# Residual summed in PSUM by TensorE at two stage boundaries, and another order of the first weight loads of the slot tiles

## The diff under test

In the last two attention layers TensorE adds x to the PSUM banks, by one matmul with the identity for each half (y_residual), in places where filler matmuls stood; the statistics are read from PSUM (stats_y), and ScalarE copies the sum from PSUM to x (close_act), which the normalisation waits for. In latent attention y_start stands behind the transposes. In the slot tiles a tile's load is split in gate and up (load_up) and down (load_down): tile 1's gate and up weights are requested first, then, when the first gather has landed, tile 2's gate and up weights, then both tiles' down weights.

```diff
--- before.py
+++ after.py
@@ -367,11 +367,15 @@
         def half(k):
             return range(2 * k, 2 * k + 2)
 
-        def ln_dve_stats(dve, n, k):
+        def y_of(t):
+
+            return ps[:, 6 + t // 2, (t % 2) * D:(t % 2 + 1) * D]
+
+        def ln_dve_stats(dve, n, k, summed=False):
 
             c = Count(LNS * (2 * n + k))
             for t in half(k):
-                last = nc.vector.bn_stats(stats[:, t, :], x[:, t, :])
+                last = nc.vector.bn_stats(stats[:, t, :], y_of(t) if summed else x[:, t, :])
             last.then_inc(ln_step, 1)
             dve.wait_ge(ln_step, c.up())
             for t in half(k):
@@ -383,6 +387,8 @@
         def ln_dve_norm(dve, n):
             for k in range(2):
                 dve.wait_ge(ln_pow, 2 * n + k + 1)
+                if n in IN_PSUM:
+                    dve.wait_ge(x_ready, 2 * (n - 1) + k + 1)
                 for t in half(k):
                     last = nc.vector.tensor_scalar(xn[:, t, :], x[:, t, :], mv[:, t, 0:1], rstd[:, t:t + 1], ALU.subtract, ALU.mult)
                 last.then_inc(ln_xn, 1)
@@ -460,6 +466,26 @@
             for t in range(NT):
                 last = y_tile(t, o(t), w, first, final)
             return last
+
+
+        IN_PSUM = (4, 5)
+
+        def y_residual(k):
+
+            nc.tensor.matmul(ps[:, 6 + k, :], ident[:], flat(x[:, 2 * k:2 * k + 2, :]), start=False, stop=False, skip_group_check=True)
+
+        def stats_y(dve, n, whole):
+
+            for k in range(2):
+                dve.wait_ge(*((y_done, n + 1) if k == 0 else whole))
+                ln_dve_stats(dve, n + 1, k, True)
+
+        def close_act(act, n):
+
+
+            for k in range(2):
+                act.wait_ge(ln_step, LNS * (2 * (n + 1) + k) + 1)
+                nc.scalar.activation(flat(x[:, 2 * k:2 * k + 2, :]), ps[:, 6 + k, :], ACT.Copy).then_inc(x_ready, 1)
 
         def close_y(dve, n, whole):
 
@@ -1798,7 +1824,9 @@
                     some(values_x, 2 * n + 1, 1)
                 some(out_x, 2 * n, 0)
                 if n == -2:
-                    busy(pe, 4, 10)
+                    for k in range(2):
+                        y_residual(k)
+                    busy(pe, 4, 2)
                 some(turn_x, 2 * n + 4, 0)
                 if within(2 * n + 2):
                     mix_ctx(pe, n + 1, 1)
@@ -1922,6 +1950,7 @@
 
             for n in range(-3, H // 2):
                 pair_step(n)
+            close_act(act, 3)
 
         def l1x_dve(dve):
             ln_dve_norm(dve, 3)
@@ -2043,7 +2072,7 @@
             dve.wait_ge(l1["placed"], 2)
             for n in range(-2, H // 2):
                 pair_step(n)
-            close_y(dve, 3, (b_used, NX + H))
+            stats_y(dve, 3, (b_used, NX + H))
 
 
 
@@ -2136,9 +2165,9 @@
         def l1a_pe(pe):
             l1a_tables(pe)
             busy(pe, 3, 2)
+            ln_pe(pe, 4, idle=(3, 0, 2, 2))
             pe.wait_ge(x_ready, 8)
             y_start(R_PB)
-            ln_pe(pe, 4, idle=(3, 0, 2, 2))
             pe.wait_ge(la["wl"], 3)
             l1a_keys(pe)
             l1a_project(pe, 0, 0, (0,))
@@ -2151,7 +2180,7 @@
             for t in range(NT):
                 last = nc.tensor.transpose(ps[:, 3, t * HD:(t + 1) * HD], lt[:, t * P:(t + 1) * P], ident[:])
             last.then_inc(la["lt"], 1)
-            busy(pe, 2, 4)
+            y_residual(0)
             pe.wait_ge(la["lte"], 2)
             pe.wait_ge(la["km"], 3)
             for j in range(STEPS):
@@ -2164,7 +2193,8 @@
                     for a in range(2):
                         l1a_out(pe, j - 2, j % 2, a)
                 if j == 0:
-                    busy(pe, 2, 6)
+                    y_residual(1)
+                    busy(pe, 2, 2)
                 if j == STEPS - 1:
                     l1a_out(pe, j - 1, 0, 0)
                     busy(pe, 2, 3)
@@ -2246,6 +2276,7 @@
                 turned(j)
             hi_part(act, "b", 0, NA + STEPS - 1, L1A)
             outs(STEPS - 1, 1)
+            close_act(act, 4)
 
         def masked_of(j):
             return st if j not in MASK_PE else ps[:, 3, :]
@@ -2317,7 +2348,7 @@
                     if j:
                         outs(j - 1, (j - 1) % 2)
             outs(STEPS - 1, 1)
-            close_y(dve, 4, (b_used, NA + H // 2))
+            stats_y(dve, 4, (b_used, NA + H // 2))
 
 
 
@@ -2332,11 +2363,18 @@
             by_row = w_l1f.rearrange("k p m -> (k p) m")
 
             def load_tile(r, slot, first, half, row):
+                load_up(r, slot, first, half, row)
+                load_down(r, slot, first, half, row)
+
+            def load_up(r, slot, first, half, row):
                 chunks = w_l1f[bass.ds(first, FULL)].rearrange("k p m -> p k m")
                 sp.dma_start(tw[:, slot, 0:FULL, 0:4 * P], chunks[:, :, 0:4 * P]).then_inc(tile_loaded[r], 16)
                 for g in range(2):
                     units = w_l1f[bass.ds(half, 1), :, 2 * P * g:2 * P * (g + 1)].rearrange("a p (c m) -> (a p) c m", c=C2)[:, :, bass.ds(row, P // 2)]
                     sp.dma_start(tw[:, slot, FULL, 0:2 * P].rearrange("p (c g m) -> p g c m", c=C2, g=2)[:, g], units).then_inc(tile_loaded[r], 16)
+
+            def load_down(r, slot, first, half, row):
+                chunks = w_l1f[bass.ds(first, FULL)].rearrange("k p m -> p k m")
                 sp.dma_start(tw[:, slot, 0:FULL, 4 * P:6 * P], chunks[:, :, 4 * P:6 * P]).then_inc(down_loaded[r], 16)
                 at = nc.s_assert_within(half * P + row, 0, 4 * CH1 * P - P, skip_runtime_bounds_check_because="the shared chunk's rows from its middle at most")
 
@@ -2355,18 +2393,28 @@
                     sp.dma_start(xn_d[first:first + 2 * P].rearrange("(t p) d -> p t d", p=P), xn[:, 2 * k:2 * k + 2, :]).then_inc(xn_stored, 16)
             sp.wait_ge(rows_set, WV + 16)
             sp.wait_ge(mo["expert"], mo_at("expert", 1))
-            for m in range(1, TILES):
-                r = m % RAWS
+            def where(m):
                 e = sp.value_load(expert_of[0:1, m:m + 1], min_val=0, max_val=E1 - 1)
-                if m >= RAWS:
-                    sp.wait_ge(mo["up"], mo_at("up", m - RAWS + 1))
-                    sp.wait_ge(mo["dw_lo"], mo_at("dw_lo", m - RAWS + 1))
                 pair = e // 2
                 odd = nc.s_assert_within(e - 2 * pair, 0, 1, skip_runtime_bounds_check_because="the lowest bit of e")
                 first = nc.s_assert_within(pair * CH1 + odd * CHUNKS, 0, 4 * CH1 - FULL, skip_runtime_bounds_check_because="four pairs of CH1 chunks")
                 half = nc.s_assert_within(pair * CH1 + FULL, 0, 4 * CH1 - CHUNKS, skip_runtime_bounds_check_because="the chunk that a pair shares")
                 row = nc.s_assert_within(odd * (P // 2), 0, P // 2, skip_runtime_bounds_check_because="half a chunk")
-                load_tile(r, slot_of_tile(m), first, half, row)
+                return m % RAWS, slot_of_tile(m), first, half, row
+
+
+            second, third = where(1), where(2)
+            load_up(*second)
+            sp.wait_ge(gather_landed[0], 16)
+            load_up(*third)
+            load_down(*second)
+            load_down(*third)
+            for m in range(3, TILES):
+                r = m % RAWS
+                if m >= RAWS:
+                    sp.wait_ge(mo["up"], mo_at("up", m - RAWS + 1))
+                    sp.wait_ge(mo["dw_lo"], mo_at("dw_lo", m - RAWS + 1))
+                load_tile(*where(m))
             for r in range(2):
                 sp.wait_ge(rows_out[r], 16 * ((PLACED + 1 - r) // 2))
             for k in range(2):
```

## The computation

```python
x = x + _L0_xattn_ref(_layernorm(x), ctx_2048, ...)
x = x + _L0_attn_ref(_layernorm(x), ...)
x = x + _L0_ffn_ref(_layernorm(x), ...)
x = x + _L1_xattn_ref(_layernorm(x), ctx_2048, ...)   # ends in: return out @ o_w + o_b
x = x + _L1_attn_ref(_layernorm(x), ...)              # ends in: return y @ W_proj + b_proj
x = x + _L1_ffn_ref(_layernorm(x), ...)

def _layernorm(x, axis=-1, eps=1e-05):
    m = jnp.mean(x, axis=axis, keepdims=True)
    v = jnp.var(x, axis=axis, keepdims=True)
    return (x - m) / jnp.sqrt(v + eps)

# _L1_ffn_ref: each token goes to its top 2 of 8 experts
for e in range(NUM_EXPERTS):
    h = jax.nn.silu(x @ w1[e].T) * (x @ w3[e].T)
    out = out + combine[:, e:e + 1] * (h @ w2[e].T)
```

## Where the time went without the edit

| what | value |
|---|---|
| time, median of 3 runs (lowest to highest) | 792.55 us (789.72 to 794.78) |
| time of the profiled execution, its span | 789.43 us, 787.6 us |
| busy: PE, DVE, ACT, POOL | 92%, 72%, 52%, 30% of the span |
| chain that ended last: PE, DVE, issue, ACT, DMA | 56%, 18%, 11%, 6%, 3% |
| end of cross-attention: first addition to x, last krot | 546.71 us, 561.19 us |
| end of latent attention: first addition to x | 653.30 us |
| up matmuls of tiles 1, 2, 3 begin | 677.91, 685.33, 692.49 us |
| SyncE's requests for the gate and up weights of tiles 3 and 14 | 681.43, 761.68 us |

### Its profile

The page is one execution under the profiler, slowest core; times in us unless marked ns, Lnnn a source line. Parts: engine busy times, 40 slices in busy tenths (PEclk is TensorE's granted clock), DMA queues, the critical chain, the costliest instruction groups (busy, mean ns, idle before and its releaser), DMA issues.

```text
span 787.6 us, 15787 instructions
## 1 busy us (share of the span) xinstructions
PE 727.2 (92%) x5914; PEld 576.8 (73%) x5914; DVE 569.0 (72%) x903; ACT 409.1 (52%) x890; POOL 235.7 (30%) x286
## 2 busy tenths in 40 slices
PE   8889998899999988989998799998979998999997
PEld 6633333678888867877876589986758886899997
DVE  6999997578888856787989566654568856766654
ACT  2878888335444434534454666664235552344442
POOL 3032111413233225442457022222134320322211
PEclk8955555799999999999999999999889999999999
DMA  6099999202221122311122011112011163999994
GB/s 196 27 153 169 174 170 180 68 14 75 81 62 42 34 61 82 99 49 46 47 61 61 7 37 32 54 28 87 14 42 43 40 213 130 335 344 341 343 339 150
DMA packets 131210, 89.24 MB, mean 113 GB/s; under 512 B 80225, under 2 KB 114273, under 8 KB 131138
## 3 DMA queue, kind: packets, MB, share of 16 engines
q1 hardware_dynamic: 129842, 84.74, 40.6%
q0 software_dynamic: 1296, 3.54, 1.4%
HBM read 65.05 MB, written 6.42 MB: 91 GB/s over the span
## 4 chain that ended last, share of the span: by engine, by line
PE 56%; DVE 18%; issue 11%; ACT 6%; POOL 4%; DMA 3%; SPq 1%; DVEq 1%; POOLq 0%; ACTq 0%
PE ps L205 10%; PE ps L207 9%; PE ps L206 9%; PE ps L2454 8%; PE ps L1722 4%; DVE x L1489 2%; PE ps L2104 2%; PE ps L1702 2%; POOL nb L874 2%; DVE qrot L2277 2%; PE ps L1192 2%; PE ps L1203 1%; ACT soft L2238 1%; PE ps L687 1%; DVE hh L1479 1%
## 5 line engine op out<-in xcount | busy, mean ns | idle before, releaser
L337 POOL TENSOR_TENSOR wa_lo<-raw,wa_hi 128x256 fp32r<-128x256 f32 (+1 forms) x76 | 86.8, 1147 | 188.2 <-ACT wa_hi L326 187.8
L337 POOL TENSOR_TENSOR wb_lo<-raw,wb_hi 128x256 fp32r<-128x256 f32 (+1 forms) x68 | 61.3, 906 | 128.3 <-ACT wb_hi L326 128.3
L967 ACT ACTIVATE kres<-ps,nb,qs 128x1024 int16<-128x1024 f32 x64 | 76.9, 1203 | 16.9 <-POOL nb L874 12.3
L1096 DVE TENSOR_REDUCE nm<-ps 128x1 f32<-128x1024 f32 x64 | 77.3, 1221 | 7.4 <-PE ps L803 5.6
L803 PE MATMUL ps<-qkt 48*128 48x512 bf16 x128 | 64.4, 605 | 6.7 <-ACT kres L967 5.8
L205 PE MATMUL ps<-xt_hi,wa_hi 128*128 128x512 f32 (+1 forms) x168 | 68.8, 409 | 1.6 <-DVE soft L1347 0.9
L2454 PE MATMUL ps<-xgt,tw 128*128 128x128 f32 x600 | 69.7, 275 | 0.5 <-ACT xgt L2550 0.5
L2454 PEld LDWEIGHTS ps<-xgt,tw 128*128 128x128 f32 x600 | 68.3, 192 | 0.8 <-ACT xgt L2550 0.7
L206 PE MATMUL ps<-xt_lo,wa_hi 128*128 128x512 f32 (+1 forms) x168 | 64.9, 386 | 0.0
L207 PE MATMUL ps<-xt_hi,wa_lo 128*128 128x512 f32 (+1 forms) x168 | 64.8, 386 | 0.0
L205 PE MATMUL ps<-wb_hi,ot_hi 128*128 128x256 f32 x192 | 57.1, 297 | 1.6 <-DVE ot_lo L2282 0.9
(11 more groups left out here) (441 smaller groups left out, 1886.5 us busy)
## 6 DMA issues: line engine op xcount, KB each, us to landing
tw<-w_l1f SPq DMA_DIRECT2D x15, 1280.0 KB, 7.7
tw<-w_l1f SPq DMA_DIRECT2D x15, 640.0 KB, 8.2
raw<-w_l0a SPq DMA_DIRECT2D x16, 256.0 KB, 2.9
raw<-w_l1p SPq DMA_DIRECT2D x32, 128.0 KB, 2.1
raw<-w_l1x SPq DMA_DIRECT2D x32, 128.0 KB, 2.1
raw<-w_l1a SPq DMA_DIRECT2D x16, 256.0 KB, 2.6
tw<-w_l1f SPq DMA_DIRECT2D x60, 64.0 KB, 7.7
raw<-w_l0f SPq DMA_DIRECT2D x12, 256.0 KB, 2.7
```

Source lines behind the costliest of these rows:

```text
L337: last = nc.gpsimd.tensor_tensor(split_lo, src, split_hi.bitcast(F32), ALU.subtract)
L967: nc.scalar.activation(ei[:, n % RING, :], slot(n), ACT.Exp, bias=nb[:, n % 3:n % 3 + 1], scale=qs[:, col:col + 1], accum_out=sums[:, u, k ...
L1096: nc.vector.tensor_reduce(nm[:, n % 3:n % 3 + 1], slot(n), AX.X, ALU.max, negate=True).then_inc(x0["nm"], 1)
```

## On the chip

The edit cost 0.78% of the run time.

| what | before | after |
|---|---|---|
| median of 17 runs each (lowest to highest) | 789.72 us (783.78 to 794.78) | 795.37 us (792.56 to 800.35) |
| ratio after to before, 95% interval | | 1.0078 (1.0059 to 1.0097) |
| profiled execution, its span | 789.43, 787.6 us | 792.56, 790.8 us |
| busy PE, DVE, ACT, POOL | 92, 72, 52, 30% | 92, 72, 52, 30% |

The change costs 0.78%; times the 789.72 us of before that is 6.2 us (4.7 to 7.7). The two profiles stand only 3.2 us apart in span, because stretches ahead of the slot tiles, some of them ahead of any changed code, differ from profile to profile; so the stages are compared by durations between fixed instructions. The marks are the last ot_lo instruction of each attention layer (VectorE's low part of the attention output), and first_at, the VectorE instruction behind which the requests for tile 1 follow.

What follows compares the result with a forecast made beforehand. The prediction took the kernel as a relay of TensorE, VectorE and ScalarE at stage boundaries, with TensorE and weight loads nearly full in the slot tiles. +0.6 - 0.2 + 0.5 gave about +0.9 us, so 793.4 us; range 790 to 797.

Steps and rivals of the forecast that it cites:

- End of cross-attention: Boundary of cross-attention and latent attention: y_start behind the transposes starts TensorE's work later, near 549.9, costing about 0.6 us.
- End of latent attention: Boundary to the slot tiles: VectorE gains about 1.2 us, ScalarE's copies delay table load and split; 0.2 us gained.
- VectorE's gain: Boundary of latent attention and slot tiles: VectorE again gains about 1.2 us.
- Slot tiles: TensorE's 1.2 us wait before the first gather goes, but tile 1's late split loses it and adds 0.5 us.
- the late split: Slot tiles: ScalarE's split of tile 1's down weights would run near 683 to 684.4, where it ran at 678.88.
- Residual matmuls in place of fillers: Both attention boundaries: the fillers left out and the residual matmuls cost TensorE the same.
- The way to the other side: ScalarE's late split blocks nothing and y_start fits a TensorE wait: -1.2 -1.2 -1.2, 789.0 us, still within 1%.
- The gain that the change does bring: Slot tiles: first gather takes about 4.5 us instead of 6.62, so TensorE's 1.2 us wait before it goes.

## Afterwards

### Why the prediction was right in direction and short in size

The main cause of the measured outcome is where tile 1's down weights stand in the queue. The change requests them behind tile 2's gate and up weights and behind a wait for the first gather; ScalarE, which must split them into high and low parts before it can do the gate of tile 1 and copy the tokens of tile 2, then waited 8.16 us instead of 0.20, TensorE waited 4.54 us, and its next 40 matmuls, at half clock for most of their time, took 7.24 us instead of 4.63. With only the order of loads changed the kernel was 7.6 us slower (four runs, interval 4.9 to 10.3), with only the residual part 0.6 us faster (2.9 faster to 1.7 slower), and with tile 1's down weights requested right behind its gate and up weights, all else as changed, 1.2 us slower (0.8 faster to 3.2 slower).

The forecast was 0.9 us slower, as a sum of three terms, with a range of 790 to 797 us and 94% for a move within 1%. Measured were 795.37 us and 0.78%, about 6.2 us over the 789.72 us of the kernel before. That 795.37 us lies inside the range is in part luck: the forecast started from 792.55 us, the median of three runs, 2.8 us above the median of seventeen. From 789.72 us the same range would end near 794.2 us. The loss itself is seven times the forecast one.

Two marks are used below: ot_lo, the last low part of the attention output that VectorE computes in an attention layer, and first_at, the VectorE instruction ahead of the requests for tile 1's weights.

- *End of cross-attention, forecast +0.6 us because y_start, behind the transposes, would start TensorE's work later.* In size this held, at like clock. From the last ot_lo of cross-attention to the last addition for the next layer's rotated keys (krot) it takes 13.57 us in the kernel with the old boundary and full clock (the one with the order alone) and 14.11 to 14.14 us in all six profiles with the new boundary: about +0.55 us. The profile of the kernel before says 16.30 us, since its granted clock was 0.79 from 546 to 562 us; compared with that profile alone the change seems to gain 2.2 us. The reason given holds for most of it: at like clock TensorE starts y_start and the transposes 4.93 instead of 4.43 us after ot_lo. Not forecast was that the product for the keys then waits 0.22 us for the low part of the transposed input, which follows ScalarE's work; it begins 9.15 instead of 8.57 us after ot_lo.
- *End of latent attention, forecast -0.2 us.* From the last ot_lo to first_at it measured -0.07 us (15.43 against 15.49 and 15.50 us). VectorE's gain is spent as forecast: the copies, the table load (1.28 us) and the split (1.47 us) stand in a row on ScalarE. Not forecast: in two of the six profiles with the new boundary the clock was 0.83 from 655 to 665 us and the stretch took 16.6 us.
- *Slot tiles, forecast +0.5 us.* This is the step that missed, in size and not in kind. The forecast named the late split, the gate and the token copy behind it, and the wait of TensorE. It had the split run about 17.3 us after first_at; it ran 20.4 us after. Two things were missed. The gather was taken for 4.5 us and took 5.5, from 668.01 to 673.5, and all that SyncE requests behind it waits with it. And the down weights stand behind 1,408 KB of tile 2: from the gather's landing to theirs the forecast left 7.7 us, but these 2,176 KB took 9.9 us from their first request (673.91) to the split (683.84). The kernel before shows the like, 10.4 us from its first request for tile 1's 2,176 KB (668.47) to the split (678.88). With the down weights requested ahead of tile 2's, behind the same wait, the split ran 16.5 us after first_at, near what was forecast. The term then became 3.6 us at the start of tile 2's up matmuls.
- *The time behind tile 2's start, not in the sum.* The delay was priced as it stands at that start. But tile 3's up matmuls began 6.1 us later, 2.6 us more, and the first store of the output 5.5 us later. TensorE came out of its wait at half clock, and the 40 matmuls took 2.6 us longer; that the two are equal is chance. With the wait for the gather taken away tile 2's up matmuls began at the same place (22.96 and 22.99 us after first_at) but ran at full clock, and tile 3's began 1.5 us earlier than in the changed kernel: by this pair of profiles 1.5 us of the 2.6 is the clock, and the other 1.1 us is mostly a wait for VectorE's low part of tile 1's product, which stands behind the late split of the down weights. With 20 filler matmuls in the wait the granted clock stayed at 1.00, the matmuls took 4.73 us, tile 3's start came 1.1 us and the first store 0.6 us earlier, and the kernel was 3.0 us slower than before (0.7 to 5.3) instead of 6.2; the two intervals overlap. The Trainium skill ("TensorE: Matmul & The Clock Gate", What's actually happening) says that "the default state is throttled, and activity releases the throttle"; this pair of runs agrees: 1.00 with matmuls in the wait, 0.64 over the 7.24 us without.
- *Residual matmuls in place of fillers, forecast neutral.* No run changed this alone. The kernel with the whole residual part and the old order of loads was 0.6 us faster (2.9 faster to 1.7 slower), which leaves room for no cost and for one of a microsecond.
- *The way to the other side* (ScalarE's late split blocks nothing, 789.0 us) did not happen. The Trainium skill ("PSUM — Partial Sum Buffer", Engine vs sequencer instructions) calls the queues of ScalarE, VectorE and GpSimd strictly first in, first out. The trace agrees: tile 1's gate had its input when its up matmuls ended near 679.6 and ran at 685.23, right behind the split.

The gain that the change does bring was forecast at 1.2 us and is there: tile 1's up matmuls begin 11.06 instead of 12.18 us after first_at. It is 1.1 us against a delay of 4.5.

The pause of the queue is a second, smaller cost. With tile 1's down weights requested first behind the gather wait the kernel was 2.9 us slower (1.2 to 4.7): the split waited 4.19 us and then TensorE 2.05 us, by the program for tile 2's gate and up weights. But a pause is not needed for the loss: without the gather wait and with the down weights still behind tile 2's gate and up weights it was 4.5 us slower (2.1 to 6.9), and they came as late, 20.4 us after first_at.

### What to carry to other kernels

When loads share one queue, order them by when the consumer that blocks others needs them, not by which engine is the bottleneck: the down weights were used by TensorE last, but an in-order ScalarE had to handle them before it could release TensorE. To price a wait on TensorE, add what the clock takes after it, less what TensorE would then have waited for anyway: here 1.5 us of 2.6. A filler can give back only the clock's part (0.6 to 1.1 us by the trace, 1.8 us by the medians). The request moved forward gave back more: the kernel was then 1.2 us slower than before, with no loss inside its interval. Compare stage durations only between profiles whose granted clock agrees there; one profile with a clock of 0.79 in that stretch can turn a loss of 0.55 us into a seeming gain of 2.2 us.

### What the runs showed of the hardware

- The clock after a wait is not the same in each run. After waits of 4.54 and 5.20 us the 40 matmuls took 7.24 and 6.27 us; after a wait of 2.76 us they took 4.73, at full clock; and after one of 2.45 us 6.31 us, a longer time after a shorter wait. Ahead of tile 1's up matmuls a wait of 1.35 us was followed by 6.10 us at a clock of 0.76, and waits of 1.22 and 1.85 us in other runs by 4.73 us. The other run at full clock had 20 fillers and a wait of 0.54 us. What else decides it stays open.
- A request can hold the engine that makes it. With the gather wait taken away SyncE's last two requests for tile 1's down weights, which then stand behind tile 2's gate and up weights, took 4.84 us, 1.22 in the kernel before; and taking the gather wait away did not bring the weights earlier (20.4 us after first_at in both kernels).
